# FFN steps of a fused Mamba and mixture-of-experts kernel moved one state ahead

## The diff under test

All FFN steps of bodies 1 to 3 stand one state earlier in the lists of VectorE, ScalarE and TensorE (the gated sum at state 1 for 2, the lower half of the normalised rows at 4 for 5, the router at 5 and 6 for 6 and 7, the silu block at 7 for 8, the products of the hidden rows from 10 for 11). GpSimd's four small steps stand at state 2 for 3, which puts them ahead of its input of state 7 and its product of state 2. The turn of the third hidden quarter goes from step 15 to step 14, behind the turn of z; the first downs stay in step 15. The lists of who multiplies by C shift too, and body 3 has five such products on VectorE instead of six. The statistics' sums of the input's layernorm go from ahead of the first product delta*u to behind the second state's scan, and GpSimd's power for them goes behind its inputs of states 2 and 3. ScalarE waits in body 1 for the last lower part of the weights ahead of its silu block, as the silu results overwrite the raw weights.

```diff
--- before.py
+++ after.py
@@ -47,9 +47,9 @@
 
     ON_DVE = [
         list(range(NS)),
-        [1, 2, 3, 5, 6, 8, 9, 10, 12, 14, 15],
-        [1, 8, 9, 10, 14, 15],
-        [1, 8, 9, 10, 14, 15],
+        [1, 2, 3, 4, 5, 7, 8, 9, 12, 14, 15],
+        [1, 7, 8, 9, 14, 15],
+        [1, 7, 8, 14, 15],
     ]
 
 
@@ -57,7 +57,7 @@
 
 
     LOW_AT = [8, 9, 10, 11]
-    LOW_THEN = [3, 4, 5, 6]
+    LOW_THEN = [2, 3, 4, 5]
 
     def on_dve(b, n):
         return n in ON_DVE[b]
@@ -400,7 +400,7 @@
                         state_input(b, n + LEAD)
                     elif proj:
                         state_input(b + 1, n + LEAD - NS)
-                    if ffn and n == 3:
+                    if ffn and n == 2:
                         inv_std(b - 1)
                     if not on_dve(b, n):
                         c_times_h(b, n)
@@ -424,9 +424,9 @@
             gp.wait_ge(ld_consts, 32)
             gp.tensor_tensor(diag_d[:, :, :], ident.unsqueeze(1).to_broadcast([P, EC, P]),
                              dcol.unsqueeze(2).to_broadcast([P, EC, P]), ALU.mult).then_inc(diag_ready, 1)
-            z_inv_std()
             for n in range(FIRST, LEAD):
                 state_input(0, n)
+            z_inv_std()
             body(0)
             body(1)
             body(2)
@@ -570,23 +570,25 @@
                         hidden_out(b - 2, 2)
                     if b >= 2 and n == 1:
                         hidden_out(b - 2, 3)
+                    if ffn and n == 2:
+                        normalise(b - 1)
                     if ffn and n == 3:
-                        normalise(b - 1)
-                    if ffn and n == 4:
                         xn_high(b - 1)
-                    if ffn and n == 6:
+                    if ffn and n == 5:
                         router_exp(b - 1)
-                    if ffn and n == 8:
+                    if ffn and n == 7:
                         k = bank_of("g2", b - 1)
                         act.wait_ge(w_full[k], nth("g2", b - 1) + 1)
+                        if b == 1:
+                            act.wait_ge(wlo_ready, 1 + PIECES)
                         act.preload_act_table_set(SILU_SET)
                         for q in range(NQ - 1):
                             gate_silu(b - 1, q)
                         z_silu(b)
                         gate_silu(b - 1, NQ - 1)
                         act.preload_act_table_set(EXP_SET)
-                    if ffn and n in (13, 14):
-                        hidden_out(b - 1, n - 13)
+                    if ffn and n in (12, 13):
+                        hidden_out(b - 1, n - 12)
                     if ffn and n == 15:
                         z_turned(b)
 
@@ -835,6 +837,8 @@
                         if n == NS - 1:
                             c_times_h(0, n)
                         if n == 1:
+                            z_sums()
+                        if n == 3:
                             z_shift()
                         if n == 8:
                             for k in range(1, B):
@@ -845,23 +849,23 @@
                         c_times_h(b, n - 1)
                     if on_dve(b, n) and (n == NS - 1 or on_dve(b, n + 1)):
                         c_times_h(b, n)
-                    if ffn and n == 2:
+                    if ffn and n == 1:
                         gate_y(b - 1)
                         row_stats(b - 1)
+                    if ffn and n == 4:
+                        xn_low(b - 1)
+                    if b >= 2 and n == 5:
+                        finish(b - 2)
                     if ffn and n == 5:
-                        xn_low(b - 1)
-                    if b >= 2 and n == 6:
-                        finish(b - 2)
-                    if ffn and n == 6:
                         k = bank_of("sc", b - 1)
                         dve.wait_ge(w_full[k], nth("sc", b - 1) + 1)
                         router_max(b - 1, wb[k])
                         router_ranks(b - 1, wb[k])
-                    if ffn and n == 7:
+                    if ffn and n == 6:
                         k = bank_of("sc", b - 1)
                         router_weights(b - 1, wb[k], w_read[k])
-                    if ffn and n >= 11 and n - 11 < NQ:
-                        hidden(b - 1, n - 11)
+                    if ffn and n >= 10 and n - 10 < NQ:
+                        hidden(b - 1, n - 10)
 
             dve.wait_ge(ld_in, 32)
             for c in range(EC):
@@ -879,7 +883,6 @@
             z_rows(0, B)
             x_proj_out(0)
             z_rows(B, B * TC)
-            z_sums()
             dve.wait_ge(w_read[0], 2)
             dve.wait_ge(w_read[1], 2)
             dve.tensor_tensor(flat(du[:, 0, :, :]), flat(delta[:, 0, :, :]), flat(u[:, 0, :, :]), ALU.mult).then_inc(du_ready, 1)
@@ -1125,38 +1128,39 @@
                             dt_proj(k)
                     if not ffn and n == 14:
                         turn_z(0)
-                    if b == 1 and n == 4:
+                    if b == 1 and n == 3:
                         pe.wait_ge(w_read[2], nth("sc", 0))
                         keep_warm(wb[2], 3)
+                    if ffn and n == 3:
+                        turn_xn(b - 1)
+                    if b == 1 and n == 3:
+                        keep_warm(wb[2], 6)
+                    if b >= 2 and n == 3:
+                        downs_of(b - 2, 3)
                     if ffn and n == 4:
-                        turn_xn(b - 1)
-                    if b == 1 and n == 4:
-                        keep_warm(wb[2], 6)
-                    if b >= 2 and n == 4:
-                        downs_of(b - 2, 3)
-                    if ffn and n == 5:
                         router(b - 1)
                         gates(b - 1, 0)
+                    if ffn and n == 5:
+                        gates(b - 1, 1)
                     if ffn and n == 6:
-                        gates(b - 1, 1)
-                    if ffn and n == 7:
                         gates(b - 1, 2)
+                    if ffn and n == 8:
+                        gates(b - 1, 3)
                     if ffn and n == 9:
-                        gates(b - 1, 3)
-                    if ffn and n == 10:
                         ups(b - 1, 0)
                         ups(b - 1, 1)
+                    if ffn and n == 10:
+                        ups(b - 1, 2)
                     if ffn and n == 11:
-                        ups(b - 1, 2)
+                        ups(b - 1, 3)
                     if ffn and n == 12:
-                        ups(b - 1, 3)
+                        turn_hidden(b - 1, 0)
                     if ffn and n == 13:
-                        turn_hidden(b - 1, 0)
+                        turn_hidden(b - 1, 1)
                     if ffn and n == 14:
-                        turn_hidden(b - 1, 1)
                         turn_z(b)
+                        turn_hidden(b - 1, 2)
                     if ffn and n == 15:
-                        turn_hidden(b - 1, 2)
                         downs_of(b - 1, 0)
 
             pe.wait_ge(warm_ready, 1)
```

## What the kernel has to compute

```python
def step(state, xs):
    d_t, B_t, C_t, u_t = xs
    dA = jnp.exp(d_t[..., None] * A)
    state = state * dA + (d_t * u_t)[..., None] * B_t[:, None, :]
    y_t = jnp.einsum('ben,bn->be', state, C_t)
    return (state, y_t)
...
y = y + D[None, :, None] * u
y = y * jax.nn.silu(z)
...
x = x + jnp.tanh(g_xattn[0]) * ssm(ctx_1024, layernorm(x))
xn = layernorm(x)
w, idx = top_k(softmax(xn @ router_w), 2)          # weights scaled to sum 1
act = jax.nn.silu(gate) * up                       # per expert, 256 -> 128
x = x + jnp.tanh(g_ffn[0]) * sum_over_experts(w * (act @ down_proj))
```

## Where the time went without the edit

| | before |
|---|---|
| median of the timed runs | 193.97 us |
| profiled execution, its own time | 194.77 us |
| its span in the trace | 192.6 us |
| VectorE busy | 151.8 us (79%), x300 |
| GpSimd busy | 133.3 us (69%), x127 |
| ScalarE busy | 118.6 us (62%), x241 |
| TensorE busy | 159.1 us (83%), x904 |
| 90 to 115 us: VectorE, GpSimd busy of 25.0 | 22.50, 23.23 us |
| 130 to 155 us: VectorE, GpSimd busy of 25.0 | 21.90, 23.03 us |
| 160 to 193 us: VectorE, GpSimd, TensorE busy of 33.0 | 12.91, 1.28, 29.26 us |
| granted TensorE clock, 50 to 75 us, and 75 to 193 us | 0.80, 1.00 |

### Its profile

The page is one execution under the profiler, slowest core; times in us unless marked ns, Lnnn a source line. Parts: engine busy times, 40 slices in busy tenths (PEclk is TensorE's granted clock), DMA queues, the critical chain, the costliest instruction groups (busy, mean ns, idle before and its releaser), DMA issues.

```text
span 192.6 us, 2779 instructions
## 1 busy us (share of the span) xinstructions
PE 159.1 (83%) x904; PEld 133.3 (69%) x904; DVE 151.8 (79%) x300; ACT 118.6 (62%) x241; POOL 133.3 (69%) x127
## 2 busy tenths in 40 slices
PE   7689959497607986997589889987896999989994
PEld 7658856376407965886478668866775888778883
DVE  0589994997999799899978889999699897364411
ACT  3359479989695548955855597594739942361320
POOL 1164798499996999994999999999999730200000
PEclk9999999855965799999999999999999999999999
DMA  5912999289865004410502560000010000010000
GB/s 156 310 44 104 367 442 412 110 334 429 339 219 216 3 0 204 187 49 17 201 0 80 196 218 0 2 2 3 0 54 0 3 0 0 0 54 0 3 22 32
DMA packets 6797, 23.18 MB, mean 120 GB/s; under 512 B 1144, under 2 KB 4096, under 8 KB 4736
## 3 DMA queue, kind: packets, MB, share of 16 engines
q1 hardware_dynamic: 5168, 21.69, 29.1%
q10 hardware_dynamic: 1616, 1.33, 2.2%
HBM read 21.84 MB, written 1.18 MB: 119 GB/s over the span
## 4 chain that ended last, share of the span: by engine, by line
PE 34%; DVE 28%; ACT 16%; POOL 10%; issue 8%; DMA 3%; DVEq 0%; SPq 0%; POOLq 0%
PE wb L1074 7%; PE yb L958 6%; POOL dbu L356 4%; DVE hps L670 4%; POOL ch L366 4%; PE wb L1013 4%; ACT dab L481 4%; DVE conv_h L670 3%; PE wb L1015 3%; PE wb L1014 3%; DVE raw_gs L807 3%; DVE ch L702 3%; DMA conv_h<-in_conv_w_t 3%; DVE dab L680 3%; ACT L582 2%
## 5 line engine op out<-in xcount | busy, mean ns | idle before, releaser
L356 POOL TENSOR_TENSOR dbu<-du,b_rows 128x512 f32<-128x512 f32 x62 | 78.0, 1280 | 2.6 <-DMA b_rows<-bc_hbm 2.3
L481 ACT ACTIVATE dab<-delta,a_neg 128x255 f32<-128x255 f32 x96 | 41.0, 464 | 27.8 <-DVE conv_h L670 15.9
L958 PE MATMUL yb<-consts_sb,ch 128*128 128x128 f32 x256 | 39.9, 293 | 5.7 <-DVE ch L702 4.5
L958 PEld LDWEIGHTS yb<-consts_sb,ch 128*128 128x128 f32 x256 | 33.0, 151 | 12.5 <-DVE ch L702 5.7
L366 POOL TENSOR_TENSOR ch<-conv_h,c_rows 128x512 f32<-128x512 f32 x25 | 32.1, 1283 | 5.3 <-PE yb L958 2.9
L670 DVE TENSOR_TENSOR_SCAN conv_h<-dab,dbu 128x512 f32<-128x512 f32 x25 | 29.8, 1205 | 0.0
L670 DVE TENSOR_TENSOR_SCAN hps<-dab,dbu 128x512 f32<-128x512 f32 x23 | 28.1, 1223 | 1.8 <-ACT dab L481 0.5
L1013 PE MATMUL wb<-whi,ctx_hi 128*128 128x512 f32 x56 | 24.1, 430 | 4.1 <-ACT raw_gs L534 3.4
L1074 PE MATMUL wb<-down_sb,raw_gs 128*128 128x256 f32 x112 | 26.3, 380 | 0.3 <-DVE raw_gs L807 0.3
L1074 PEld LDWEIGHTS wb<-down_sb,raw_gs 128*128 128x128 f32 x112 | 20.3, 190 | 2.8 <-DVE raw_gs L807 0.5
L1015 PE MATMUL wb<-whi,ctx_lo 128*128 128x512 f32 x56 | 22.0, 393 | 0.0
(11 more groups left out here) (150 smaller groups left out, 267.3 us busy)
## 6 DMA issues: line engine op xcount, KB each, us to landing
b_rows<-bc_hbm SPq DMA_DIRECT2D x7, 1024.0 KB, 5.0
c_rows<-bc_hbm SPq DMA_DIRECT2D x7, 1024.0 KB, 4.7
raw_gs<-in_w_gate_up SPq DMA_DIRECT2D x1, 2048.0 KB, 12.7
x_sb<-in_x ACTq DMA_DIRECT2D x1, 1024.0 KB, 8.4
down_sb<-in_w_down SPq DMA_DIRECT2D x1, 1024.0 KB, 16.5
out<-x_sb SPq DMA_DIRECT2D x3, 256.0 KB, 2.1
conv_h<-in_conv_w_t SPq DMA_DIRECT2D x1, 512.0 KB, 5.4
b_rows<-bc_hbm SPq DMA_DIRECT2D x1, 512.0 KB, 7.1
```

The costliest lines, as they stand in the source:

```text
L356: gp.tensor_tensor(halves(dbu[:, g % RING, :]), du[:, b % 2, :, :], row_of(b_rows, b, n), ALU.mult)\
L481: last = act.activation(dst[:, c, 1:L], delta[:, b, c, 1:L], ACT.Exp, scale=a_neg[:, c, n:n + 1])
L958: return pe.matmul(yb[:, o:o + P], src[:, c, t * P:(t + 1) * P], ident, start=start, stop=stop, is_transpose=True)
```

## On the chip

Run time went down by 1.2%.

The changed kernel takes 191.94 us (median of 10 runs, 191.75 to 193.29) against 193.99 us before (10 runs, 193.69 to 195.02): a ratio of 0.9883, 95% interval 0.9855 to 0.9911. The medians are 2.05 us apart. Executions over 1.5% above the fastest of their kernel are left out of the ratios; here there are none. The profiled execution after took 193.29 us, the longest of its ten (eight of them lie at 191.75 to 192.12 us), with a span of 191.5 us.

A forecast was written before the change was run, and what follows sets the result against it. Up to about 160 us GpSimd and VectorE together were taken to hold the kernel. Gains of 0.4 + 0.6 + 1.0 + 0.4 + 0.3 + 0.1 = 2.8 us gave 191.2 us, range 189.2 to 193.8.

The forecast's parts named there:

- two helps against one stall: Body 3's chain behind VectorE's wait: GpSimd's small steps start about 2.5 us sooner, and their statistics come a scan earlier.
- The sum of the three bodies: VectorE's waits for the normalised rows in three bodies, 3.9 us in all: about half to be gained.
- Body 2: Gain from the earlier normalised rows in body 2: only some 0.4 us, with GpSimd 93% busy between 90 and 115 us.
- Body 3: Gain from the earlier normalised rows in body 3, where the chain runs through GpSimd's small steps: about 1.0 us.
- the product given to GpSimd: Saves 0.69 us on VectorE, of which 0.3 is counted, as VectorE also waits there for TensorE's ups.
- Body 1: Gain from the earlier normalised rows in body 1: about 0.6 us.
- The last turns: End of body 3: TensorE's turns hold the gated sum 1.09 us; moving hidden rows' turn from step 15 gains about 0.4.
- The start: The input's layernorm sums only move within VectorE's own list: about 0.1 us gained.
- The way to the other side: Gated sum and silu meet unfinished turns or gates; every body loses about 0.7 us: 196.0 us (slower by over 1%: 0.07).

## Review

### Why the prediction was right in its direction and off in its terms

The prediction was 191.2 us, a gain of 2.8 us, within 189.2 to 193.8 us; measured were 191.94 us, a gain of 2.05 us. The main cause of the gain is the one it named: the normalised rows of the FFN come sooner, because the row statistics on VectorE and the inverse deviation on GpSimd both stand one state earlier, and VectorE's waits ahead of their lower half fell from 3.9 to 1.6 us in three bodies. With only these two edits, and TensorE's pauses filled with small matmuls, the kernel took 192.28 us for 194.20 of the kernel before, timed beside it. The filling was not tried on the kernel before; its trace shows the full clock from 66 us on, so by the clock there was nothing for it to gain in bodies 2 and 3. The total came out well, but the terms below did not come one by one as they were priced.

- **The two edits belong together.** The prediction took it that GpSimd's small steps start about 2.5 us sooner and that the statistics they read come a scan earlier too, as two helps against one stall. They are more. GpSimd's steps moved alone gave 199.05 us: GpSimd then stands 1.56 us for the statistics in body 2, TensorE 1.79 us for one of its late products, and TensorE's clock falls. All other edits without GpSimd's gave 203.73 us: the rows come 3.25 us later, and behind the wait for them TensorE runs at half its clock. Of the 11.8 us lost there about 4.25 us are the clock's, an estimate from the rows of a kernel that kept TensorE busy.
- **The shift of the other FFN steps** wasn't priced. The two edits alone gave 194.01 us in the median of 12 runs, scattered from 191.92 to 195.51 us. In the one profiled, TensorE paused 0.62 and 1.12 us ahead of the downs in body 2, its granted clock then was 0.50, and eight downs took 3.25 us for 1.89. Filling the pauses gave 192.28 us, and body 2 from gated sum to gated sum 34.89 us for 36.53. In the changed kernel's trace TensorE pauses only once ahead of these downs, for 0.69 us in body 2 and 1.35 us in body 3, and the clock stays at 1.00. That the clock explains the spread of the other runs was not seen in traces of them; the filled pauses make it likely. That the other steps' shift is what keeps the clock up is likewise argued, not shown.
- **The sum of the three bodies,** predicted as about half of the 3.9 us of waits (2.0 us): 0.51 + 0.93 + 0.26 = 1.70 us.
- **Body 2, predicted at only some 0.4 us, as GpSimd is 93% busy.** Measured: 0.93 us. For GpSimd the bound held: its own round, from its first product of body 2 to that of body 3, gained only 0.09 us (35.44 before, 35.35 after). VectorE got ahead of it instead: that product of body 3 began 1.30 us behind VectorE's first scan before, and 2.14 us after. The inputs, four states ahead, allow this. So 0.84 of the 0.93 us are distance that VectorE took from GpSimd.
- **Body 3, predicted at 1.0 us, and 0.3 us more for the product given to GpSimd.** These are the terms that were mis-sized: together 0.26 us were measured. First, the distance gained in body 2 was missing here. GpSimd, 0.84 us further behind, began its power for the inverse deviation 6.10 us behind the first scan for 7.71, so 1.61 us sooner and not 2.5, where in body 2 it was 2.43 us (5.26 for 7.69). VectorE's wait ahead of the lower half fell only from 1.63 to 1.14 us, in body 2 from 1.62 to 0.47. Second, the time of the product went into a new wait. The first hidden rows start 13.90 us behind the lower half before and 13.91 us after, whatever VectorE does in between: they wait for TensorE's ups. So VectorE stood 1.58 us before them, where it had stood 0.62. With the product back on VectorE that wait was 0.62 us, the distance again 13.91 us, and the last gated sum came at the same time, 147.31 for 147.34 us from the first copy; the medians (192.26 and 191.94 us) leave the 0.3 us open.
- **Body 1, predicted at about 0.6 us:** 0.51 us. VectorE's wait of 0.63 us went, but the agreement may be luck. TensorE's clock is at half for some microseconds in this body before and after, and from its gated sum to the next it took 36.41 us in one trace and 37.60 us in another of two kernels that do not differ up to there.
- **The last turns, predicted at about 0.4 us for a turn of hidden rows moved out of the last step:** the gated sum's wait for them fell from 1.09 to 0.75 us and the tail by 0.31 us. The reason was given wrongly in part. The first downs ran at 157.36 us for 159.41 us and no longer waited for hidden rows, because the hidden rows themselves come a state sooner; the turn that left step 15 wasn't tried alone.
- **The start, where the sums of the input's layernorm move behind the second state's scan, predicted at about 0.1 us:** the first scan came 0.71 us sooner and body 0 gave 0.79 us back, as the sums then stood between the scans. With the sums put back the kernel took 192.03 us.
- **The way to the other side,** that gated sum and silu meet unfinished work and all bodies lose 0.7 us, did not come: the gated sum waits for nothing in bodies 1 to 3. The danger that the experiments met was TensorE's clock, which the prediction did not mention.

### What to carry to other kernels

Where engines run lists in order and hand work round a ring, price a step's move by what its input and its reader do at the new place: a step moved ahead of its input stalls its engine, and the stall can come back through the others. Distance gained inside a list is only time if less waiting remains at the end of it; subtract the work that now stands behind the step, and ask what the next wait hangs on. Where one engine paces the round, another can gain on it only once: what body 2 showed as a gain was missing in body 3. Look at TensorE's short pauses ahead of a dense group too, for a halved clock there can cost as much as the pause (eight downs took 1.36 us longer behind a pause of 1.12 us). Six spare matmuls of about 0.23 us each in the pauses of a body did no visible harm; thirty put the rows behind them 2.60 us later.

### What the runs showed of the hardware

- The granted clock of TensorE fell to 0.50 (1.2 GHz) not only behind a pause of 3.93 us but also behind two of 0.62 and 1.12 us; the same pauses a body later left it at 1.00, and so did pauses of 2.13 and 0.89 us in the kernel before. The Trainium skill, "TensorE: Matmul & The Clock Gate", section "A second HAM failure mode: psum-queue depth-cycling", tells of throughput lost to such a fall where TensorE is idle for moments between groups of matmuls. The trace agrees in body 2, at 3.25 us for 1.89 in eight downs, and not in body 3, where they took 1.89 us.
- The first projections ran at 0.50 in the changed kernel's profiled execution and at 1.00 in that of before, which moved all that followed by 0.83 us. In the experiments' traces the same stretch, 8 to 11 us, showed 0.50, 1.00 and 1.00 with the changed start, and 0.62, 0.55, 1.00 and 0.69 with the start of before. Spans of single profiles are therefore compared from a common point behind the start.
